# Ternary sums interleaved on GpSimd, and one weight load moved ahead of a transpose and the stores

## The chip, the cores and the metric

One Trainium2 chip, one of its cores. The metric is the device time of one execution in microseconds (us). The kernel before takes 1497.61 us (median of three runs, 1491.7 to 1498.91).

## The reference

For 64 batches of 128 rows with 512 columns, a gated linear unit with quantised down weights:

```python
scale = cond @ norm_w.T + 1.0
ms = mean(x * x, axis=-1)
h = x * (scale[:, None, :] * rsqrt(ms + 1e-6))
val, gate = split(h @ up_w.T)            # 2 x 2048 columns
h = val * gelu(gate)
hq = round(h * 127 / max|h|) / (127 / max|h|)    # per row
wq = clip(round(down_w / mean|down_w|), -1, 1) * mean|down_w|
out = hq @ wq.T + x
```

## The kernel before

The rows are worked in 16 **groups** (g) of four batches, 512 rows each. In a group the up product runs over eight **units** (u) of 256 value and 256 gate columns; a unit is seven block products of 12 matmuls each, 84 in all (a Strassen-like scheme of 2x2 blocks, hence all the sums and differences of blocks). In a unit TensorE (PE) makes V1, V2, T2, T3, T1, T4, G2 in that order. V1 and V2 come from weights that stay in `wres`; the other five come from a window `wwin` with two slots, each 1280 KB, which SyncE (SP) fills from DRAM. `load_weights(n, u)` waits on `p3_ready` until unit n - 1 (counted over all groups) is done and then loads the weights of unit u + 1 into the slot that this unit has freed. So `load_weights(g * 8, 0)` waits for unit 7 of the group before and loads unit 1's weights.

After unit 7 of group g, PE makes the down product of group g - 1 (`down(g - 1)`: seven `down_product`s, L1539), again with sums. Its first two need no sums; then it waits until `tsum_ready` has all 32 ternary sums and `qsum_ready` all 32 sums of the quantised rows. The ternary sums are made once, for all groups; the quantised ones once a group. Both are GpSimd (POOL) work: `sum_ternary` (L619 to L627, four instructions for each of eight k) and `sum_quantised(g, k)` (L636 to L642, four instructions, which wait for DVE's rounding of unit k at L1065).

POOL also prepares the next group's input: `rms` (three tiny instructions, the last at L529 gives `rstd`), `split_rows` (L562 to L572) and `split_sums` (L578). In `before` the order on POOL is `prepare(2)`, all of `sum_ternary`, then `group(2)`: `sum_quantised` 0 and 1, `rms`, and so on.

VectorE (DVE) scales the next group's input with `rstd` (`scale_tile`, L1004), in unit 2 and in unit 7, between `value1` (L1011) and `gate2` (L1016). `gate2` frees the last product (G2) of the unit on PE. ScalarE (ACT) rounds the scaled rows to f16 (`high_rows`, L694) in units 3 and 7, and the sums (`high_sums`, L702) in unit 4 and behind unit 7, once `turn_first` has landed.

SP's queue is an order written out by hand. At a group's end it holds `turn_first(g + 1, 1)` (a DMA transpose of three blocks, L381), `turn_sums(g + 1, 1)` (four blocks, L387, which waits for POOL's last `split_sums`), `load_x` (four DMAs), `store_group` (eight DMAs, L414), then `units`, whose first entries are the loads of unit 1's and unit 2's weights (L395). PE needs the result of `turn_sums` at the third product (T2, operand S2) of the next group's unit 0.

The first group works differently and group 15 ends in another way; neither is touched, but for the order of SP's entries ahead of groups 2 and 15.

Of the kernel before, what the change touches and what calls it, by code (L numbers as in the profile page):

```python
# [9 lines left out]
ALU = mybir.AluOpType  # L10
# [33 lines left out]
def bass_bitlinear_glu_kernel(  # L44
# [11 lines left out]
    KD = D // P  # L56
    NF = FF // P
    TG = 4
    NT = TG * P
    G = NBATCH // TG  # L60
    NU = NF // 2
# [13 lines left out]
    with ExitStack() as ctx:  # L75
# [3 lines left out]
        def sem(name):  # L79
            return ctx.enter_context(nc.semaphore(name))  # L80
# [93 lines left out]
        down_turned = sem("down_turned")  # L174
# [86 lines left out]
        down_ready = sem("down_ready")  # L261
        tsum_ready = sem("tsum_ready")
# [22 lines left out]
        def xpair(g, p):  # L285

            return 2 * g - 2 + p

        def turned_x(par, p, first, last):

            return hT[:, par, :, :, :, :].rearrange("p k a c n -> p (k a c) n")[:, 4 * first:4 * last,
                                                                              p * P:(p + 1) * P]
# [29 lines left out]
        def tern_block(k, r, c):  # L322

            at = (2 * k + r) * D + c * TH
            return tern[:, at:at + TH]

        def tern_t1(k):
            return tmp16[:, k * TH:(k + 1) * TH]

        def tern_t2(k):  # L330
            return tmp16[:, (NU + k) * TH:(NU + k + 1) * TH] if k < 4 else tsum2[:, (k - 4) * TH:(k - 3) * TH]

        def tern_t4(k):
            return stage16[:, (3 * NU + k) * TH:(3 * NU + k + 1) * TH]
# [17 lines left out]
        def _(sp):  # L352
# [22 lines left out]
            def turn_first(g, p, par):  # L375
                e = xpair(g, p)
                if g > 1:
                    sp.wait_ge(p3_ready, NU * g - NU)
                sp.wait_ge(lo_ready, 4 * e + 2)
                src = xs[:, 0:3, :, :].rearrange("p k a n -> p (k a n)")  # L380
                sp.dma_start_transpose(turned_x(par, p, 0, 3), src).then_inc(a_turned, 16)  # L381

            def turn_sums(g, p, par):
                e = xpair(g, p)
                sp.wait_ge(lo_ready, 4 * e + 4)
                src = xs[:, :, :, :].rearrange("p k a n -> p (k a n)")
                sp.dma_start_transpose(turned_x(par, p, 3, 7), src).then_inc(s_turned, 16)  # L387

            def load_residual(g, p):
                load_rows(xres[:, p, :, :], g, p, xres_loaded[p])  # L390
# [59 lines left out]
            def units(g, par, more):  # L450
                n = g * NU
                for u in range(NU):
                    if more or u < NU - 1:
                        load_weights(n + u, u)
                    if u in (1, 2):
                        sp.wait_ge(stored, 128 * g - 128)
                        load_residual(g - 1, u - 1)
                    if more:
                        if u in (3, 7):
                            turn_first(g + 1, u // 4, par)  # L460
                        if u == 4:
                            turn_sums(g + 1, 0, par)
                        if u == 5:
                            load_x(g + 1, 1)
# [10 lines left out]
            for u in range(NU):  # L475
                load_weights(NU + u, u)
                if u in (2, 3, 4):
                    turn_down(u - 2)
                if u == 2:
                    load_residual(0, 0)  # L480
                    load_residual(0, 1)
                if u == 3:
                    turn_first(2, 0, 0)
                if u == 4:
                    turn_sums(2, 0, 0)
                    load_x(2, 1)
                if u == 6:
                    turn_down(3)
                if u == 7:
                    turn_first(2, 1, 0)  # L490
            turn_sums(2, 1, 0)
            load_x(3, 0)
            store_group(0)
            for g in range(2, G - 2):
                units(g, (g + 1) % 2, True)
                turn_sums(g + 1, 1, (g + 1) % 2)
                load_x(g + 2, 0)
                store_group(g - 1)
            units(G - 2, 1, True)
            turn_sums(G - 1, 1, 1)  # L500
            store_group(G - 3)
            units(G - 1, 0, False)
# [8 lines left out]
        def _(pool):  # L511
# [8 lines left out]
            def rms(pair, at):  # L520

                pool.wait_ge(ssq_ready, 2 * pair + 2)
                pool.tensor_tensor(msq[:, at:at + 2], ssq[:, at:at + 2], rms_consts[:, 0, at:at + 2],
                                   ALU.mult).then_inc(msq_ready, 1)
                pool.wait_ge(msq_ready, 2 * pair + 1)
                pool.tensor_tensor(msq[:, at:at + 2], msq[:, at:at + 2], rms_consts[:, 1, at:at + 2],
                                   ALU.add).then_inc(msq_ready, 1)
                pool.wait_ge(msq_ready, 2 * pair + 2)
                pool.tensor_tensor(rstd[:, at:at + 2], msq[:, at:at + 2], rms_consts[:, 2, at:at + 2],  # L529
                                   ALU.pow).then_inc(rstd_ready, 2)  # L530
# [43 lines left out]
            def split_sums(g, p):  # L574
                e = xpair(g, p)
                for i in range(2):
                    pool.wait_ge(hi_ready, 4 * e + 3 + i)
                    pool.tensor_tensor(xs[:, 2 * i:2 * i + 2, 1, :], ssum[:, 2 * i:2 * i + 2, :],  # L578
                                       xs[:, 2 * i:2 * i + 2, 0, :], ALU.subtract).then_inc(lo_ready, 1)
# [31 lines left out]
                split_rows(g, 1)  # L611
                split_sums(g, 1)

            def sum_ternary():

                pool.wait_ge(down_turned, 16 * KD)
                pool.wait_ge(down_ready, TG)
                for k in range(NU):
                    pool.tensor_tensor(tern_t1(k), tern_block(k, 0, 1), tern_block(k, 0, 0),  # L619
                                       ALU.subtract).then_inc(tsum_ready, 1)  # L620
                    pool.wait_ge(tsum_ready, 4 * k + 1)
                    pool.tensor_tensor(tern_block(k, 0, 1), tern_block(k, 1, 1), tern_block(k, 0, 1),
                                       ALU.subtract).then_inc(tsum_ready, 1)
                    pool.tensor_tensor(tern_t2(k), tern_block(k, 1, 1), tern_t1(k),
                                       ALU.subtract).then_inc(tsum_ready, 1)
                    pool.wait_ge(tsum_ready, 4 * k + 3)
                    pool.tensor_tensor(tern_t4(k), tern_block(k, 1, 0), tern_t2(k),  # L627
                                       ALU.subtract).then_inc(tsum_ready, 1)

            def sum_quantised(g, k):  # L630

                pool.wait_ge(q_ready, g * NU + k + 1)
                if k == 0 and (not isinstance(g, int) or g > 1):
                    pool.wait_ge(d_ready, 7 * g - 7)
                before = 4 * NU * g - 4 * NU + 4 * k
                pool.tensor_tensor(q_sum(k, 0), q_block(k, 1, 0), q_block(k, 1, 1), ALU.add).then_inc(qsum_ready, 1)  # L636
                pool.wait_ge(qsum_ready, before + 1)
                pool.tensor_tensor(q_sum(k, 1), q_sum(k, 0), q_block(k, 0, 0), ALU.subtract).then_inc(qsum_ready, 1)  # L638
                pool.tensor_tensor(q_block(k, 1, 0), q_block(k, 0, 0), q_block(k, 1, 0),  # L639
                                   ALU.subtract).then_inc(qsum_ready, 1)  # L640
                pool.wait_ge(qsum_ready, before + 2)
                pool.tensor_tensor(q_sum(k, 2), q_block(k, 0, 1), q_sum(k, 1), ALU.subtract).then_inc(qsum_ready, 1)  # L642

            def group(g):

                sum_quantised(g - 1, 0)
                sum_quantised(g - 1, 1)
                rms(2 * g + 2, 0)
                sum_quantised(g - 1, 2)
                split_rows(g + 1, 0)  # L650
                sum_quantised(g - 1, 3)
                split_sums(g + 1, 0)
                sum_quantised(g - 1, 4)
                sum_quantised(g - 1, 5)
                sum_quantised(g - 1, 6)
                rms(2 * g + 3, 2)
                sum_quantised(g - 1, 7)
                split_rows(g + 1, 1)
                split_sums(g + 1, 1)

            prepare(2)
            sum_ternary()
            with pool.Fori(0, 6) as r:
                group(2 * r + 2)
                group(2 * r + 3)
            group(G - 2)
            for k in range(NU):
                sum_quantised(G - 2, k)
# [1004 lines left out]
```

## Time and profile before

| | |
|---|---|
| median of three runs | 1497.61 us |
| profiled execution, its own time | 1496.88 us |
| its span, first to last instruction | 1495.1 us |
| granted clock of TensorE, mean | 0.995 |
| busy: PE / PE weight load | 96% / 85% |
| busy: DVE / POOL / ACT | 73% / 49% / 47% |
| DMA, mean share of 16 engines | about 61% |

How to read it: busy time is a share of the span; what matters here is where PE, which is nearly always busy, isn't. "Idle before" is the time in which an engine did nothing ahead of an instruction, with the instruction or DMA that ended it. A timeline merges runs of instructions of one line into one row, with their number behind the x.

### The profile page before, as it was taken

How to read it: one execution, taken by the hardware profiler on the slowest of the kernel's cores; microseconds unless marked ns; L12 is line 12 of the kernel's file. 1: busy time of each engine (PE TensorE's matmuls, PEld its weight loads, DVE VectorE, ACT ScalarE, POOL GpSimd, SP SyncE). 2: the span in 40 equal slices, each digit the busy share in tenths (PEclk: the TensorE clock that was granted, in tenths of full speed). 3: DMA queues.
4: the chain of work that ended last, by engine and by line, in shares of the span. 5: the costliest groups of instructions: out<-in, count | busy, mean ns of one | idle time of the engine just before them, and what ended most of it. 6: DMA issues, size and time to landing. Idle time of an engine off the chain costs nothing.

```text
span 1495.1 us, 32988 instructions
## 1 busy us (share of the span) xinstructions
PE 1435.5 (96%) x12868; PEld 1264.6 (85%) x12868; DVE 1088.8 (73%) x1489; ACT 708.3 (47%) x1158; POOL 732.1 (49%) x876
## 2 busy tenths in 40 slices
PE   6898999799999999999999999999999999999997
PEld 4776887688888888888888888888888888888885
DVE  6776876586767778676777767677786767777666
ACT  6776653344535344453535445353544435354342
POOL 4674126654536455454545545464554536456340
PEclk9999999899999999999999999999999999999999
DMA  5477776357576555757666575765557666555623
GB/s 171 185 258 245 199 192 200 108 155 227 173 208 188 175 164 158 224 177 203 192 166 170 155 224 183 201 196 155 184 158 218 183 180 210 140 193 154 208 107 85
DMA packets 175574, 271.75 MB, mean 182 GB/s; under 512 B 125248, under 2 KB 125824, under 8 KB 158400
## 3 DMA queue, kind: packets, MB, share of 16 engines
q1 hardware_dynamic: 174816, 269.39, 60.8%
q8 instruction: 102, 1.67, 0.5%
q14 instruction: 48, 0.39, 0.1%
q10 hardware_dynamic: 608, 0.30, 0.1%
HBM read 212.63 MB, written 27.39 MB: 161 GB/s over the span
## 4 chain that ended last, share of the span: by engine, by line
PE 48%; issue 20%; POOL 18%; DMA 5%; SPq 4%; DVE 3%; ACT 2%; POOLq 0%; DVEq 0%; ACTq 0%
PE banks L1389 37%; PE banks L1539 8%; DMA wwin<-ws_scratch 3%; POOL stage L638 2%; POOL stage L636 2%; POOL stage L642 2%; SPq L414 2%; POOL xs L578 1%; DMA xin<-in_x_dram 1%; SPq L387 1%; POOL stage L536 1%; PE banks L1363 1%; PE banks L1528 1%; POOL tmpw L543 1%; POOL ssum L562 1%
## 5 line engine op out<-in xcount | busy, mean ns | idle before, releaser
L1389 PE MATMUL banks<-hT,wwin 128*128 128x256 f16 x7680 | 868.3, 273 | 35.9 <-DMA wwin<-ws_scratch 9.4
L1389 PEld LDWEIGHTS banks<-hT,wwin 128*128 128x128 f16 x7680 | 748.4, 98 | 133.3 <-DMA wwin<-ws_scratch 13.2
L1389 PE MATMUL banks<-hT,wres 128*128 128x256 f16 x3072 | 358.5, 273 | 2.6 <-DVE wres L995 2.6
L1389 PEld LDWEIGHTS banks<-hT,wres 128*128 128x128 f16 x3072 | 301.0, 98 | 38.5 <-DVE hT L1171 2.3
L636 POOL TENSOR_TENSOR stage<-q 128x256 f16<-128x256 f16 x112 | 87.6, 782 | 392.8 <-DVE q L1065 392.8
L1016 DVE TENSOR_TENSOR tcd<-banks,tcd 128x512 f32<-128x512 f32 x128 | 88.1, 688 | 188.1 <-PE banks L1389 188.0
L1046 DVE TENSOR_TENSOR runmax<-tcd,runmax 128x1024 f32<-128x1024 f32 x112 | 156.4, 1397 | 73.0 <-ACT tcd L759 71.3
L768 ACT ACTIVATE tcd<-tcd,unscale 128x512 f32<-128x512 f32 x128 | 92.5, 722 | 145.9 <-DVE tcd L1016 145.9
L733 ACT COPY ta<-banks 128x512 f32<-128x512 f32 x128 | 75.0, 586 | 179.7 <-PE banks L1389 179.7
L1055 DVE TENSOR_TENSOR h<-h,banks 128x1024 f32<-128x1024 f32 x128 | 154.7, 1210 | 0.0
L776 ACT ACTIVATE tcd<-banks,unscale 128x512 f32<-128x512 f32 x128 | 88.1, 688 | 128.1 <-PE banks L1389 127.6
L759 ACT ACTIVATE tcd<-h 128x1024 f32<-128x1024 f32 x112 | 118.6, 1059 | 29.4 <-DVE h L1036 29.4
L578 POOL TENSOR_TENSOR xs<-ssum,xs 128x512 f16<-128x512 f32 x60 | 68.3, 1160 | 116.5 <-ACT xs L702 116.5
L739 ACT COPY tb<-banks 128x512 f32<-128x512 f32 x128 | 74.6, 583 | 106.2 <-PE banks L1389 106.0
L1030 DVE SCALAR_TENSOR_TENSOR h<-tb,unscale,tcd 128x512 f32<-128x512 f32 x128 | 108.5, 848 | 19.6 <-DVE tb L1021 2.9
L764 ACT COPY tcd<-banks 128x512 f32<-128x512 f32 x128 | 74.9, 585 | 99.0 <-PE banks L1389 88.0
L1036 DVE SCALAR_TENSOR_TENSOR h<-ta,unscale,tcd 128x512 f32<-128x512 f32 x128 | 113.1, 884 | 3.8 <-ACT tcd L776 1.7
L1065 DVE TENSOR_SCALAR q<-h 128x1024 f16<-128x1024 f32 x120 | 89.7, 747 | 20.7 <-issue 20.5
L639 POOL TENSOR_TENSOR q<-q 128x256 f16<-128x256 f16 x112 | 104.7, 934 | 0.0
L638 POOL TENSOR_TENSOR stage<-stage,q 128x256 f16<-128x256 f16 x112 | 99.7, 890 | 8.8
L1011 DVE TENSOR_TENSOR ta<-banks,ta 128x512 f32<-128x512 f32 x128 | 87.4, 683 | 20.4 <-ACT runmax L756 13.0
L1109 DVE SCALAR_TENSOR_TENSOR xres<-banks,ctok,xres 128x256 f32<-128x256 f32 x196 | 85.3, 476 | 20.8 <-PE banks L1539 20.0
(146 smaller groups left out, 1391.0 us busy)
## 6 DMA issues: line engine op xcount, KB each, us to landing
wwin<-ws_scratch SPq DMA_DIRECT2D x120, 1280.0 KB, 5.9
xres<-in_x_dram SPq DMA_DIRECT2D x68, 256.0 KB, 6.9
out_dram<-xres SPq DMA_DIRECT2D x128, 128.0 KB, 2.5
xin<-in_x_dram SPq DMA_DIRECT2D x60, 256.0 KB, 4.2
ws_scratch<-wwin SPq DMA_DIRECT2D x8, 1280.0 KB, 5.7
stage<-in_L_cond_up_w_dram SPq DMA_DIRECT2D x16, 512.0 KB, 5.0
sc<-scale_scratch SPq DMA_DIRECT2D x60, 128.0 KB, 4.4
q<-in_L_cond_down_w_dram SPq DMA_DIRECT2D x2, 1024.0 KB, 7.5
```

What stands on the lines that cost most here:

```text
L636: pool.tensor_tensor(q_sum(k, 0), q_block(k, 1, 0), q_block(k, 1, 1), ALU.add).then_inc(qsum_ready, 1)
L638: pool.tensor_tensor(q_sum(k, 1), q_sum(k, 0), q_block(k, 0, 0), ALU.subtract).then_inc(qsum_ready, 1)
L639: pool.tensor_tensor(q_block(k, 1, 0), q_block(k, 0, 0), q_block(k, 1, 0), ALU.subtract).then_inc(qsum_ready, 1)
L759: act.activation(dst, src, ACT.Abs).then_inc(abs_ready, 1)
L768: act.activation(tc, tc, ACT.Gelu, scale=unscale[:, u, 1:2]).then_inc(gelu2_ready, 1)
L1030: dve.scalar_tensor_tensor(out=h_half(u, 1), in0=two(tb[:, :]), scalar=unscale[:, u, 0:1], in1=two(tc), op0=ALU.mult, op1=ALU.mult).then_i ...
L1036: dve.scalar_tensor_tensor(out=h_half(u, 0), in0=two(ta[:, u % 2, :]), scalar=unscale[:, u, 0:1], in1=two(td), op0=ALU.mult, op1=ALU.mult) ...
L1046: dve.tensor_tensor(rm, tcd[:, :, :], rm, ALU.max).then_inc(maxstep, 1)
L1055: dve.tensor_tensor(two(h_pair(u)), two(h_pair(u)), stat_ps.unsqueeze(1).to_broadcast([P, 2, NT]), ALU.mult).then_inc(hscaled, 1)
L1065: dve.tensor_scalar(dst[:, 2 * u * NT:(2 * u + 2) * NT], h_pair(u), ROUND, ROUND, ALU.add, ALU.subtract).then_inc(q_ready, 1)
L1389: last = pe.matmul(ps[:, jj * TH:(jj + 1) * TH], wtile(u, w, w_part, jj, k), hT[:, par, a, a_part, k, :], start=fresh and first, stop=jj = ...
L1539: last = pe.matmul(ps[:, p * TH:(p + 1) * TH], rows(k)[:, p * P:(p + 1) * P], weights(k), start=fresh and p == 0 and k == 0, stop=p == 1 a ...
```

## The change

Two edits that are independent of each other. On POOL, `sum_ternary` becomes a function of k, and group 2 calls it for each k behind `sum_quantised(1, k)` (behind the split where one stands at that k). The four instructions for a k are unchanged. The order of everything else in a group stays. The loop of 2 x 6 groups becomes group 2, a loop of 2 x 5 and one more group. On SP, the load of unit 1's weights stands ahead of `turn_sums`, `load_x` and `store_group` and not behind them.

```diff
             def units(g, par, more):
                 n = g * NU
                 for u in range(NU):
-                    if more or u < NU - 1:
+                    if u > 0 and (more or u < NU - 1):
                         load_weights(n + u, u)
...
+            load_weights(2 * NU, 0)
             turn_sums(2, 1, 0)
             load_x(3, 0)
             store_group(0)
             for g in range(2, G - 2):
                 units(g, (g + 1) % 2, True)
+                load_weights((g + 1) * NU, 0)
                 turn_sums(g + 1, 1, (g + 1) % 2)
                 load_x(g + 2, 0)
                 store_group(g - 1)
             units(G - 2, 1, True)
+            load_weights((G - 1) * NU, 0)
             turn_sums(G - 1, 1, 1)
             store_group(G - 3)
...
-            def sum_ternary():
-                pool.wait_ge(down_turned, 16 * KD)
-                pool.wait_ge(down_ready, TG)
-                for k in range(NU):
...
+            def sum_ternary(k):
+                if k == 0:
+                    pool.wait_ge(down_turned, 16 * KD)
+                    pool.wait_ge(down_ready, TG)
...
-            def group(g):
+            def group(g, first=False):
+                for k in range(NU):
+                    if k == 2:
+                        rms(2 * g + 2, 0)
+                    if k == 7:
+                        rms(2 * g + 3, 2)
+                    sum_quantised(g - 1, k)
+                    if k == 2:
+                        split_rows(g + 1, 0)
+                    if k == 3:
+                        split_sums(g + 1, 0)
+                    if first:
+                        sum_ternary(k)
                 split_rows(g + 1, 1)
                 split_sums(g + 1, 1)
 
             prepare(2)
-            sum_ternary()
-            with pool.Fori(0, 6) as r:
-                group(2 * r + 2)
+            group(2, True)
+            with pool.Fori(0, 5) as r:
                 group(2 * r + 3)
+                group(2 * r + 4)
+            group(G - 3)
             group(G - 2)
```

## Rows read from the trace of the kernel before

**Rows 1.** First line of the page.
```profile
span 1495.1 us, 32988 instructions
```

**Rows 2.** Waits, longest first: who waited for whom, us in total, times, longest.
```profile
PE banks L1389 <- DMA wwin<-ws_scratch: 9.4, 10, 2.2
PE banks L1389 <- DVE tcd L1016: 9.4, 2, 9.0
...
PEld banks L1389 <- DMA wwin<-ws_scratch: 13.2, 14, 2.5
```

**Rows 3.** Timeline of PE in group 2: start, us, what, idle before and its releaser.
```profile
272.93 2.74 PE L1389 MATMUL banks<-hT,wwin 128*128 128x256 f16 x12 [9.04 <-DVE tcd L1016]
275.47 3.89 PE L1389 MATMUL banks<-hT,wres 128*128 128x256 f16 x24
```

**Rows 4.** Windows: busy us of PE, PEld, DVE, ACT, POOL, clock, DMA, GB/s.
```profile
272.90:275.40 2.50, 2.47 (x12) 1.78 (x13) 2.37 (x3) 0.72 (x1) 1.90 (x3) 0.50 0.04 10
```

**Rows 5.** Timeline of DVE in unit 2 of group 2.
```profile
270.15 2.12 DVE L1004 SCALAR_TENSOR_TENSOR xin<-xin,rstd,sc 128x512 f32<-128x512 f32 x2 [8.68 <-POOL rstd L529]
```

**Rows 6.** Timeline of POOL: ternary sums, then group 2's first `rms`.
```profile
237.84 0.67 POOL L619 TENSOR_TENSOR tmpw<-tern 128x256 f16<-128x256 f16 x1 [7.35 <-PE banks L1528]
...
259.75 1.65 POOL L619 TENSOR_TENSOR tmpw<-tern 128x256 f16<-128x256 f16 x1
...
269.32 0.70 POOL L529 TENSOR_TENSOR rstd<-msq,rms_consts 128x2 f32<-128x2 f32 x1
```

**Rows 7.** Timeline of PE: starts of groups and of down products, two stalls.
```profile
237.53 2.78 PE L1389 MATMUL banks<-hT,wres 128*128 128x256 f16 x24
...
322.45 3.66 PE L1539 MATMUL banks<-tern,q 128*128 128x256 f16 x32
...
335.55 2.78 PE L1389 MATMUL banks<-hT,wres 128*128 128x256 f16 x24
...
409.08 3.66 PE L1539 MATMUL banks<-tern,q 128*128 128x256 f16 x32
...
434.99 6.72 PE L1389 MATMUL banks<-hT,wwin 128*128 128x256 f16 x60 [0.86 <-DMA wwin<-ws_scratch]
...
1184.42 4.10 PE L1389 MATMUL banks<-hT,wwin 128*128 128x256 f16 x36 [1.74 <-ACT tb L739]
...
1371.84 3.66 PE L1539 MATMUL banks<-tern,q 128*128 128x256 f16 x32
...
1458.30 3.66 PE L1539 MATMUL banks<-tern,q 128*128 128x256 f16 x32
```

**Rows 8.** Timeline of SP's queue at the end of group 3.
```profile
410.85 1.46 SPq L381 DMA_TRANSPOSE hT<-xs  x1
417.63 1.99 SPq L387 DMA_TRANSPOSE hT<-xs  x1
...
427.75 4.12 SPq L395 DMA_DIRECT2D wwin<-ws_scratch  x2
```

**Rows 9.** Timeline of POOL in group 3: `split_sums` of unit 4, `split_rows` of unit 7.
```profile
379.06 2.28 POOL L578 TENSOR_TENSOR xs<-ssum,xs 128x512 f16<-128x512 f32 x2 [5.24 <-ACT xs L702]
...
407.18 0.73 POOL L562 TENSOR_TENSOR ssum<-xin 128x256 f32<-128x256 f32 x1 [1.29 <-DVE xin L1004]
```

**Rows 10.** Costliest groups of the page: POOL's slowest kind of sum.
```profile
L639 POOL TENSOR_TENSOR q<-q 128x256 f16<-128x256 f16 x112 | 104.7, 934 | 0.0
```

**Rows 11.** L387 in the stretch of 410 to 420 us: issue to landing.
```profile
DMA to landing us min/median/max: 4.8/4.8/4.8
```

**Rows 12.** SP's queue in the first group, and L387's landing from 130 to 135 us.
```profile
130.91 0.35 SPq L395 DMA_DIRECT2D wwin<-ws_scratch  x1
133.53 5.92 SPq L387 DMA_TRANSPOSE hT<-xs  x1
...
DMA to landing us min/median/max: 9.6/9.6/9.6
```

**Rows 13.** DMA issues of the page: KB each, median us to landing.
```profile
wwin<-ws_scratch SPq DMA_DIRECT2D x120, 1280.0 KB, 5.9
```

More of the change, by code:

```diff
@@ L612, in prepare @@
                 split_sums(g, 1)
-            def sum_ternary():
-                pool.wait_ge(down_turned, 16 * KD)
-                pool.wait_ge(down_ready, TG)
-                for k in range(NU):
[L619 to L628, printed above, removed]
+            def sum_ternary(k):
+                if k == 0:
+                    pool.wait_ge(down_turned, 16 * KD)
+                    pool.wait_ge(down_ready, TG)
+                pool.tensor_tensor(tern_t1(k), tern_block(k, 0, 1), tern_block(k, 0, 0),
+                                   ALU.subtract).then_inc(tsum_ready, 1)
+                pool.wait_ge(tsum_ready, 4 * k + 1)
+                pool.tensor_tensor(tern_block(k, 0, 1), tern_block(k, 1, 1), tern_block(k, 0, 1),
+                                   ALU.subtract).then_inc(tsum_ready, 1)
+                pool.tensor_tensor(tern_t2(k), tern_block(k, 1, 1), tern_t1(k),
+                                   ALU.subtract).then_inc(tsum_ready, 1)
+                pool.wait_ge(tsum_ready, 4 * k + 3)
+                pool.tensor_tensor(tern_t4(k), tern_block(k, 1, 0), tern_t2(k),
+                                   ALU.subtract).then_inc(tsum_ready, 1)
             def sum_quantised(g, k):
@@ L642, in sum_quantised @@
                 pool.tensor_tensor(q_sum(k, 2), q_block(k, 0, 1), q_sum(k, 1), ALU.subtract).then_inc(qsum_ready, 1)
-            def group(g):
[L646 to L657, printed above, removed]
+            def group(g, first=False):
[11 more added lines that the diff above has]
+                        sum_ternary(k)
                 split_rows(g + 1, 1)
```

## The prediction

> **What bounds the kernel now.** I read the page first [rows 1]. PE is busy nearly all of the span and the chain that ended last runs mostly over its matmuls, so only PE's own idle time can be won. The waits of PE name two things that the diff touches [rows 2]: the weight loads, and one long wait for DVE's L1016. The other waits of PE lie in the first group, which the change leaves alone.
>
> The long wait is in unit 2 of group 2 [rows 3]. DVE stood ahead of `scale_tile` for 8.68 us [rows 5], for the `rstd` that POOL finished at 270.02, because the 32 ternary sums and two quantised blocks lie ahead of it in POOL's order [rows 6]. The reader is to see a chain of three engines in which none but POOL works.
>
> The loads I sized by the distances of the down products [rows 7]. The last, group 15, has no stall: 1458.30 - 1371.84 = 86.46 us. The down product and what goes with it takes 335.55 - 322.45 = 13.10, so eight units take 73.36, one 9.17, and its first 24 of 84 matmuls 2.62. Twelve groups, 3 to 14, take 1371.84 - 322.45 = 1049.39 us; twelve times 86.46 is 1037.52, so 11.87 us are lost in them.
>
> **The change part by part: the ternary sums.** Eight units of group 2 took 322.45 - 237.53 = 84.92 us, 11.56 more than 73.36 [rows 7]. That is more than the 9.04 of idle time. The rest is the clock: behind the pause the 12 matmuls of G2 took 2.54 us to the next row, against 12/84 of 9.17 = 1.31, and the next 24 took longer than 2.62 too [rows 3]; the granted clock of those 2.5 us is 0.50, that is 1.2 and not 2.4 GHz [rows 4]. So the stall is worth 11.5 us if all of it goes.
>
> Does it go? `rms` will stand behind two pairs of blocks. The first pair starts at about 240, when DVE has rounded unit 0 of group 1's rows; the second waits for the round of unit 1, near 250. Two blocks and `rms` more give 250 + 3.4 + 3.1 + 1.3 = 257.8, ahead of 261.5, where DVE was ready for the tile (270.15 - 8.68) [rows 5]. So it goes, with 3.7 us to spare.
>
> But POOL has the same work with less room at the end of group 2. No instruction is added; 32 are moved. Group 3 is the pattern for a group without stall, shifted by 335.55 - 237.53 = 98.02 us. There POOL's `split_sums` of unit 4 ends at 381.34 and `split_rows` of unit 7 starts at 407.18 [rows 9]; in group 2 that is 283.3 and 309.2. Between them now lie four quantised blocks (k = 4 to 7), five ternary ones (k = 3 to 7) and `rms`; the block of k = 3 is done before. A block of four, back to back beside a working DVE, costs (259.75 - 237.84)/7 = 3.13 us [rows 6]. Nine of them and 1.3 for `rms` end at 283.3 + 28.2 + 1.3 = 312.8: `split_rows` is late by 3.6 us. The bounds: at 0.67 an instruction, the quickest of these [rows 6], there is no lateness; at 0.934, the mean of the slowest kind [rows 10], the run ends at 318.3, late by 9.1.
>
> What is late next: `turn_first` follows the start of `split_rows` by 3.67 us, `turn_sums` comes 6.78 behind it, and lands 4.8 later [rows 8, 9, 11], 15.25 in all. In group 2 it would land at 309.2 + 15.3 = 324.4, and PE wants it for the third product of group 3, at 237.53 + 73.36 + 13.10 + 2.62 = 326.6. So 2.2 us are hidden, and 3.6 late costs 1.4. I take 2.0, since DVE in unit 7 may also wait some tenths for the second `rms`. The down product itself asks for the sums at 310.9 + 3.5 = 314.4, behind 312.8. This part gives 11.5 - 2.0 = 9.5 us; 11.5 at the one bound. At the other bound, PE waits 3.9 in the down product and the transposes land at 318.3 + 15.3 = 333.6, 7.0 after 326.6: 4.5 us are left.
>
> The Trainium skill (GPSIMD Engine Reference, Key points) says that GpSimd shares its SBUF interfaces with VectorE, so that the two get in each other's way when the latter has two SBUF inputs or a two-port mode. That speaks against the longer unbroken run on POOL; the trace agrees in that like instructions take 0.67 and 1.65 us [rows 6].
>
> **The weight load.** Nothing is added; one DMA of 1280 KB moves ahead of `turn_sums`, four DMAs of `load_x` and eight stores. Before, at the end of group 3, it is issued at 427.75 [rows 8], and PE waits for it in unit 1 until 434.99 [rows 7]. In the changed kernel it stands behind `turn_first`, so at 410.85 + 1.46 = 412.3, after the end of unit 7 (409.08), so its own wait is already met and nothing is queued behind it for long. It has 22 us to land in, and takes 5.9 [rows 13]. The wait goes for good; the next load (unit 2's) still goes at the end of unit 0, and `load_x` and the stores lose only 0.4 us of issue time.
>
> The worth: of the 11.87 us lost, 1.74 are a wait for ACT in group 13 [rows 7], which stays; there and in one more group some tenths more belong to the same late input rows. I take 0.6, which leaves 9.5. The waits give the bounds [rows 2]: 9.4 less the 2.2 of group 1, which the change doesn't touch, is 7.2; the weight-load side, 13.2 less 2.5, is 10.7.
>
> The cost: `turn_sums` now has the load ahead of it. The trace has one such case [rows 12]: a load at 130.91, the transpose 2.6 us behind; it sat 5.92 us in the queue and landed after 9.6. Here the transpose comes 417.63 - 412.3 = 5.3 us behind, when a load is 0.6 us from landing by its median. Its own issue ends only at 419.62, so I take no delay; and 4.8 us of landing ends at 422.4, against PE's want at 409.08 + 13.10 + 2.62 = 424.8, so that 2.4 us are hidden in each group.
>
> The Trainium skill (DMA: Bandwidth & Descriptors, Queues, rings and completion order) says that each DMA engine takes one queue's descriptors in ring order, so bytes put ahead are moved ahead. This is the rule that speaks against the edit; the one case [rows 12] agrees with it. By it alone, with the transposes wholly behind a load of 5.9 us, they would land at 412.3 + 5.9 + 4.8 = 423.0, still ahead of 424.8, and the sum stays.
>
> The sum: 9.5 + 9.5 = 19.0 us off the profiled execution's 1496.88 gives 1477.9. That execution lies 0.7 below the median of the runs shown, so against the median it is the same within what the runs scatter.
>
> **The rivals.** *Transposes behind the load.* If `turn_sums` lands 9.6 us after its issue at all group ends, as in the one case, it comes at 427.2, 2.4 us after PE wants it. Thirteen groups (3 to 15) lose 31 us and win 19: 1496.9 - 19.0 + 31 = 1509, slower. It decides from a landing of 4.8 + 2.4 + 19/13 = 8.7 us on. Against it: 5.3 us of lead where that case had 2.6 and a store in flight too. *POOL falls further behind.* At the slow bound the first edit gives 4.5: 1482.9. For it: POOL's sums are slowest right behind DVE's rounding. Against it: the run of 28 instructions at 3.13 a block has that in it. *The load is won and given back.* If the transposes land 3.2 us late at each group end, 0.8 a group, 10 us, is lost: 1487.9. *The weight load does nothing*, since the wait only names it: then 1487.4 too; against it, its issue at 427.75 and median landing of 5.9 give 433.7, close to where PE goes on.
>
> **How the numbers follow.** Both edits as worked out: 0.68, with its own range 1474 to 1481. POOL further behind: 0.12. The second edit without gain, by either way: 0.13. Slower by the transposes: 0.04. The rest, 0.03, is better than forecast by the late input rows going too: 11.87 in place of 9.5, 1475.5. The range holds all but the last of the bad cases and half of the 0.13: 1473 to 1487. What a measurement can tell from no change is about 0.5%, 7.5 us. Faster by more: 0.68 + 0.12 + 0.13 less a little for the edges, 0.92; within: 0.04; slower: 0.04.
>
> **What would show it.** Right: no idle time of PE in unit 2 of group 2, clock 1.00 there; the eight units 73.4 us; a wait of 1 to 3 us near 326 for the transposes (or, at the bound, in the down product); down products 86.5 apart, but for one or two late inputs; L395 of unit 1 issued 1.5 us behind L381. Wrong: L387 at group ends landing after more than 7 us, with PE waiting in unit 0's third product; or idle time at L1539 in the first down product with sums.

## The result, and the profile after

The changed kernel takes 1480.17 us (median of six runs, 1478.37 to 1489.61) against 1496.86 us of the kernel before, measured beside it: ratio 0.9913, 95% interval 0.9885 to 0.9941. A second series of it gave 1481.71, ratio 0.9906 (0.9891 to 0.9921). Forecast were 1477.9 and a range of 1473 to 1487. By the ratios, which take in all executions, that is a gain of 13 to 14 us (by the medians 14 to 17) where 19 were forecast, and the two edits share it quite otherwise.

The profiled execution is one of the two longer ones of the six, 1489.6 us with a span of 1487.8; the other four lie between 1478.4 and 1480.3. Its group 2 starts at 242.50 and not at 237.53 [rows 7], 5 us lost in the first two groups, ahead of what the change touches. I therefore measure from the start of group 2 on. Line numbers have moved: L1389 is now L1393, L1539 is L1543, L1004 is L1008, L529 is L532, L562 is L565. First PE's timeline of the changed kernel (start, us, what, count, idle before and its releaser), which answers to [rows 3, 7]:

```profile
242.50 2.78 PE L1393 MATMUL banks<-hT,wres 128*128 128x256 f16 x24
...
317.73 1.48 PE L1393 MATMUL banks<-hT,wwin 128*128 128x256 f16 x12 [2.79 <-DVE tcd L1020]
319.05 3.66 PE L1543 MATMUL banks<-tern,q 128*128 128x256 f16 x32
...
339.77 8.39 PE L1393 MATMUL banks<-hT,wwin 128*128 128x256 f16 x60 [4.84 <-DMA hT<-xs]
...
412.22 3.66 PE L1543 MATMUL banks<-tern,q 128*128 128x256 f16 x32
...
1178.43 4.10 PE L1393 MATMUL banks<-hT,wwin 128*128 128x256 f16 x36 [0.79 <-ACT tb L743]
...
1364.53 3.66 PE L1543 MATMUL banks<-tern,q 128*128 128x256 f16 x32
...
1450.98 3.66 PE L1543 MATMUL banks<-tern,q 128*128 128x256 f16 x32
```

The reader is to see three things. The 9.04 us in unit 2 of group 2 are gone. In their place stand 2.79 in unit 7 and 4.84 in group 3. And no row has a wait for `wwin` any more behind group 1; the one that stands at 1178.43 is the late input rows.

In numbers: the eight units of group 2 take 319.05 - 242.50 = 76.55 us, before 84.92, and 73.36 without a wait. From there to the next down product it is 412.22 - 319.05 = 93.17 us, before 86.63. So the first edit won 8.37 and lost 6.54 one group later. From 412.22 to 1364.53 are eleven groups in 952.31 us, before 1371.84 - 409.08 = 962.76, so 10.45 us are won. Of these 0.95 are a shorter wait for late input rows in group 13 (0.79, before 1.74) and 9.5 the second edit's. With the 4.97 of the start this makes +4.97 - 8.37 + 6.54 - 10.45 = -7.31, and the spans differ by 7.3.

Windows of the same execution (busy us of PE, PEld, DVE, ACT, POOL, clock, DMA, GB/s), to set beside [rows 4]:

```profile
334.90:339.70 4.80, 0.03 (x1) 0.00 (x0) 0.69 (x1) 0.00 (x0) 3.07 (x5) 1.00 0.70 125
339.70:345.00 5.30, 5.23 (x33) 4.05 (x34) 0.00 (x0) 1.17 (x2) 0.00 (x0) 0.68 0.96 263
```

Behind the pause of 4.8 us the clock falls for a while, 0.68 on the mean of 5.3 us, and the 60 matmuls take 8.39 us where 6.72 is their time.

Now where the waits come from, by POOL's timeline, which answers to [rows 6, 9]:

```profile
244.58 0.67 POOL L639 TENSOR_TENSOR stage<-q 128x256 f16<-128x256 f16 x1 [9.29 <-DVE q L1069]
...
254.03 0.67 POOL L639 TENSOR_TENSOR stage<-q 128x256 f16<-128x256 f16 x1 [4.04 <-DVE q L1069]
...
260.02 0.70 POOL L532 TENSOR_TENSOR rstd<-msq,rms_consts 128x2 f32<-128x2 f32 x1
...
288.11 0.67 POOL L622 TENSOR_TENSOR tmpw<-tern 128x256 f16<-128x256 f16 x1
...
313.50 0.20 POOL L526 TENSOR_TENSOR msq<-ssq,rms_consts 128x2 f32<-128x2 f32 x1
...
314.12 0.70 POOL L532 TENSOR_TENSOR rstd<-msq,rms_consts 128x2 f32<-128x2 f32 x1
...
321.96 1.79 POOL L565 TENSOR_TENSOR ssum<-xin 128x256 f32<-128x256 f32 x1
```

At the start of the group POOL waits 9.29 and 4.04 us for DVE's roundings. The first `rstd` is ready at 260.7, early enough. Then POOL works without a gap from 288.11 on: seven blocks of four in 25.39 us, 3.63 each. The prediction had taken 3.13, from 28 instructions between 237.84 and 259.75 of the kernel before. The two stretches side by side (same columns as above), the kernel before first:

```profile
237.84:259.75 21.91, 21.91 (x203) 19.63 (x202) 14.86 (x18) 10.25 (x17) 20.81 (x28) 1.00 0.72 228
```

```profile
288.11:313.50 25.39, 25.34 (x233) 22.46 (x232) 20.71 (x22) 13.14 (x21) 24.53 (x29) 1.00 0.67 208
```

DVE is busy for 14.86 of 21.91 us in the one, 68%, and for 20.71 of 25.39 in the other, 82%. The second `rstd` is ready at 314.82 and DVE waits for it; `split_rows` starts at 321.96, that is 79.46 behind the start of the group, where the pattern of group 3 asks for 407.18 - 335.55 = 71.63 [rows 7, 9]. SP's queue, answering to [rows 8]:

```profile
326.70 1.47 SPq L381 DMA_TRANSPOSE hT<-xs  x1
328.22 0.89 SPq L395 DMA_DIRECT2D wwin<-ws_scratch  x1
335.46 1.77 SPq L387 DMA_TRANSPOSE hT<-xs  x1
...
414.00 1.46 SPq L381 DMA_TRANSPOSE hT<-xs  x1
415.51 0.91 SPq L395 DMA_DIRECT2D wwin<-ws_scratch  x1
420.82 2.24 SPq L387 DMA_TRANSPOSE hT<-xs  x1
```

The load stands 1.5 us behind the first transpose, as worked out. At 414 `turn_sums` follows 6.8 us behind `turn_first`, as before; at 326.70 it is 8.8. It lands 4.3 us after 335.46, at 339.8, and PE goes on at 339.77.

### The profile page after: what moved, and what is told of

Read it like the earlier page. It is cut to its first block, busy times and chain, and to the rows that moved or that the text cites. A ratio compares the mean times of both kernels' runs of the same rounds, so it can differ in the third digit from the quotient of the medians.

```text
span 1487.8 us, 32909 instructions
## 1 busy us (share of the span) xinstructions
PE 1437.3 (97%) x12868; PEld 1268.1 (85%) x12868; DVE 1089.1 (73%) x1489; ACT 707.8 (48%) x1158; POOL 736.0 (49%) x876
## 4 chain that ended last, share of the span: by engine, by line
PE 83%; POOL 8%; issue 3%; DVE 2%; DMA 2%; ACT 2%; SPq 0%; DVEq 0%; POOLq 0%; ACTq 0%
PE banks L1393 70%; PE banks L1543 11%; PE banks L1367 1%; POOL stage L539 1%; PE banks L1532 1%; DMA hT<-xs 1%; POOL tmpw L546 1%; DMA wwin<-ws_scratch 1%; POOL tmpw L556 1%; POOL xs L581 1%; POOL stage L550 1%; DVE h L1059 1%; POOL tmpw L553 1%; POOL ssum L565 0%; DMA xres<-in_x_dram 0%
## 5 line engine op out<-in xcount | busy, mean ns | idle before, releaser
L1393 PE MATMUL banks<-hT,wwin 128*128 128x256 f16 x7680 | 871.8, 274 | 26.0 <-ACT ta L737 8.6
L1393 PEld LDWEIGHTS banks<-hT,wwin 128*128 128x128 f16 x7680 | 751.5, 98 | 122.0 <-issue 8.6
L1393 PE MATMUL banks<-hT,wres 128*128 128x256 f16 x3072 | 358.2, 273 | 2.6 <-DVE wres L999 2.6
L1393 PEld LDWEIGHTS banks<-hT,wres 128*128 128x128 f16 x3072 | 300.7, 98 | 38.2 <-DVE hT L1175 2.3
```

What stands on the lines that cost most here:

```text
L1393: last = pe.matmul(ps[:, jj * TH:(jj + 1) * TH], wtile(u, w, w_part, jj, k), hT[:, par, a, a_part, k, :], start=fresh and first, stop=jj = ...
```

## The experiments

Times are medians of four to twelve executions, ratios are to the kernel before in the same series. "Parent" is the kernel that an experiment's edit is made in; where the blocks are placed by hand, that is the kernel of this name below.

**The changed kernel again** (no edit).

> The changed kernel once more, unaltered, for a second profile and more times. Theory (T): GpSimd's run of ternary and quantised blocks at the end of group 2 ends late, at 3.6 us a block, so that DVE waits about 2.8 us for the second rms in unit 7 and TensorE about 4.8 us for the transposes in group 3, with some 1.7 us at half clock behind it; groups 3 to 15 are 86.5 us apart. These three should stand again within some tenths, whatever the total. Rival (R): the 4.8 us is a chance of that one execution (its first two groups were 5 us longer as well); then this profile has less than 2 us there, and lies near 1480 us.

1481.71 us, 0.9906 (0.9891 to 0.9921). PE's timeline:

```profile
315.20 2.16 PE L1393 MATMUL banks<-hT,wwin 128*128 128x256 f16 x12 [3.16 <-DVE tcd L1020]
317.16 4.69 PE L1543 MATMUL banks<-tern,q 128*128 128x256 f16 x32
...
334.64 6.72 PE L1393 MATMUL banks<-hT,wwin 128*128 128x256 f16 x60 [0.57 <-DMA hT<-xs]
...
405.42 3.66 PE L1543 MATMUL banks<-tern,q 128*128 128x256 f16 x32
```

The wait in unit 7 stands again. The wait for the transposes is 0.57 and not 4.84, so half of my expectation failed, and the rival was right about the 4.8 us. Two things differ. Here `turn_first` landed in 3.7 us (5.1 in the first profile) and `turn_sums` came 6.8 behind it (8.8 in the first). And here the clock fell behind the wait of unit 7 (the down product's 32 matmuls took 4.69 and not 3.66 us), so that PE came to group 3 later. Down product to down product is 88.26 us, 1.8 more than without a wait; with 77.33 for the eight units of group 2, the first edit's leftover is 5.8 us here, and 9.9 in the first profile. That size varies from run to run; that something is left doesn't.

**The first edit alone.**

```diff
-                    if u > 0 and (more or u < NU - 1):
+                    if more or u < NU - 1:
                         load_weights(n + u, u)
...
-                load_weights((g + 1) * NU, 0)
                 turn_sums(g + 1, 1, (g + 1) % 2)
...
```

> The first edit alone: ternary sums pair by pair, the weight load where it was. T: it wins the 11.5 us of unit 2 and gives back 2.8 in unit 7 and some 6 in group 3, so about 2 to 4 us in all: ratio to before 0.997 to 0.999. The unit-1 waits of groups 4 to 14 stay. The landing of the first transposes at the end of group 2 tells whether the load behind them slowed them (5.1 us in the changed kernel, 3.7 as a rule): without the load, 3.7, and 1.4 us less of the wait. R (prediction): it wins 9.5 us, ratio 0.9935.

1493.72 us, ratio 0.9985 (0.9975 to 0.9995): 2.2 us, and not the 9.5 of the prediction. The profile shows one loss more:

```profile
313.06 2.58 PE L1390 MATMUL banks<-hT,wwin 128*128 128x256 f16 x12 [3.14 <-DVE tcd L1017]
...
332.49 6.72 PE L1390 MATMUL banks<-hT,wwin 128*128 128x256 f16 x60 [0.56 <-DMA hT<-xs]
...
345.08 9.50 PE L1390 MATMUL banks<-hT,wwin 128*128 128x256 f16 x60 [3.25 <-DMA wwin<-ws_scratch]
```

With the old order on SP, late transposes push back everything behind them: the weight load of unit 1 goes out at 338.30 and PE waits 3.25 us for it, with a slow clock behind (9.50 for 6.72). In this execution, at 1497.38 us one of the two longest of twelve, groups 2 and 3 together win nothing: from the start of group 2 at 237.70 to the down product at 409.47 it is 171.77 us, before 171.55. The median says 2.2. The second edit takes that wait away, so that the two are not independent, though the totals (2.2 and 10.2 alone, 13 to 14 together) are too near each other's intervals to show it. Without the load behind it `turn_first` landed in 3.7 us, but so it did in the second profile of the changed kernel with the load; the 5.1 isn't shown to be the load's doing.

**The second edit alone.**

```diff
-                    if more or u < NU - 1:
+                    if u > 0 and (more or u < NU - 1):
                         load_weights(n + u, u)
...
+                load_weights((g + 1) * NU, 0)
                 turn_sums(g + 1, 1, (g + 1) % 2)
...
```

> The second edit alone: weight load moved, ternary sums in one block as before. T: all waits in unit 1 of groups 3 to 14 are gone, 9 to 10 us, ratio 0.9935; the 9.0 us stall in unit 2 of group 2 stays. R: the transposes are held by the load and the gain is under 5 us.

1485.39 us, 0.9932 (0.9918 to 0.9946), 10.2 us. PE's waits for the weights behind group 1 are gone, and the stall of unit 2 stands as it was:

```profile
271.12 2.74 PE L1392 MATMUL banks<-hT,wwin 128*128 128x256 f16 x12 [9.11 <-DVE tcd L1019]
```

The changed kernel lies 3.7 us under this one (1481.71, same series), so that is what the first edit adds to the second.

**The ternary blocks placed by hand.** The same 32 instructions and the changed queue of SP; only the order in group 2 differs. It is written out in a function that takes the place of `group(2, True)`.

```diff
+            def group_two():
+
+                sum_ternary(0)
+                sum_ternary(1)
+                sum_quantised(1, 0)
+                sum_ternary(2)
+                sum_ternary(3)
+                sum_quantised(1, 1)
+                rms(6, 0)
+                sum_ternary(4)
+                sum_quantised(1, 2)
+                split_rows(3, 0)
+                sum_ternary(5)
+                sum_quantised(1, 3)
+                split_sums(3, 0)
+                sum_ternary(6)
+                sum_quantised(1, 4)
+                sum_ternary(7)
+                sum_quantised(1, 5)
...
-            group(2, True)
+            group_two()
```

> The changed kernel with the ternary blocks placed by hand in group 2: 0 and 1 before the first quantised block, 2 and 3 before the second, 4 behind the first rms, 5 behind the split of unit 3, 6 and 7 between the quantised blocks 4 and 5. T: the same 32 instructions in the gaps in which GpSimd waited in the changed kernel (9.3 and 4.0 us); no wait in unit 2, none in unit 7, none for the transposes: 9 to 10 us less than the changed kernel, near 1470, ratio to before 0.982. R (the sums hurt DVE wherever they stand): no more than 3 us less than the changed kernel.

1476.02 us, ratio 0.9858 (0.9841 to 0.9875): some 20 us under the kernel before, 6 to 7 under the changed one and 9.4 under the second edit alone. The 6 to 7 are less than the 9 to 10 expected, which went by the long profiled execution. No wait of PE over 0.3 us is left in groups 2 and 3. POOL:

```profile
237.98 0.67 POOL L622 TENSOR_TENSOR tmpw<-tern 128x256 f16<-128x256 f16 x1 [7.56 <-PE banks L1555]
...
255.82 0.19 POOL L526 TENSOR_TENSOR msq<-ssq,rms_consts 128x2 f32<-128x2 f32 x1
...
283.28 0.67 POOL L622 TENSOR_TENSOR tmpw<-tern 128x256 f16<-128x256 f16 x1
...
300.96 0.19 POOL L526 TENSOR_TENSOR msq<-ssq,rms_consts 128x2 f32<-128x2 f32 x1
...
309.38 0.73 POOL L565 TENSOR_TENSOR ssum<-xin 128x256 f32<-128x256 f32 x1 [1.29 <-DVE xin L1031]
```

Six blocks at the start of the group take 17.84 us, 2.97 each. Five in units 5 and 6 take 17.68, 3.54 each. The second run ends ahead of DVE's rounding of unit 7, and `split_rows` again waits for DVE by 1.29 us, as in [rows 9]. The expectation counted too much room: of the 9.29 us that POOL waits in the changed kernel all but 2.1 lie ahead of the group's start at 242.50, and here the first ternary sum, which waits for PE, starts 0.3 us behind the group's start (237.98, group 2 starts at 237.67). The rest of the room is the 4.04 us, further waits in units 2 to 4, and that a quantised block can stand back: its first reader is the down product. When `split_sums` of unit 4 is done, 45.6 us behind the group's start in both kernels, six ternary blocks are made here and three in the changed kernel.

**The second rms two blocks earlier**, in the changed kernel.

```diff
-                    if k == 7:
+                    if k == (6 if first else 7):
                         rms(2 * g + 3, 2)
```

> The changed kernel, but in group 2 the second rms stands ahead of the quantised block 6 and not ahead of block 7, two blocks (about 6 us) earlier. T (what binds is where GpSimd's whole run of blocks ends): DVE's 2.8 to 3.2 us wait in unit 7 goes, but TensorE then reaches group 3 earlier and waits that much longer for the transposes, whose chain starts with the end of the run: total within 1.5 us of the changed kernel, near 1481. R (the unit-7 wait is a cost of its own, as is the clock behind it): 3 us or more less, near 1477.

1482.65 us, 0.9902 (0.9883 to 0.9921): no difference from the changed kernel. PE's timeline:

```profile
318.38 0.61 PE L1543 MATMUL banks<-tmpw,stage 128*128 128x256 f16 x4 [3.17 <-POOL stage L630]
...
332.74 8.39 PE L1393 MATMUL banks<-hT,wwin 128*128 128x256 f16 x60 [1.96 <-DMA hT<-xs]
```

The wait of unit 7 is gone, and 3.17 us stand in the down product instead, for the last ternary block, and 1.96 behind it for the transposes. What binds is the end of POOL's run, whichever of its readers waits first.

**The load behind the transposes**, with the blocks placed by hand.

```diff
-                load_weights((g + 1) * NU, 0)
                 turn_sums(g + 1, 1, (g + 1) % 2)
+                load_weights((g + 1) * NU, 0)
                 load_x(g + 2, 0)
...
```

> The kernel with the ternary blocks placed by hand, with unit 1's weight load behind turn_sums and not ahead of it, still ahead of load_x and the stores. T (what matters is only that it is ahead of the twelve DMAs of load_x and the stores, and the load ahead of the transposes costs nothing): the same within 1 us. R (the load ahead holds up the transposes in part): turn_sums lands 0.5 to 1 us sooner on the mean, without effect on the total as long as 2 us of it are hidden; if the total falls by over 3 us, the load did cost.

1490.98 us, 0.9965 (0.995 to 0.9981): 15 us slower than its parent. Both theories failed. The transposes land as they did (median 4.3 us in both). PE waits at the last product of unit 0, in five groups, every second one, 1.9 to 2.3 us each and 10.6 in all, with a slow clock behind some of them; SP's queue and DVE's timeline at the first of them:

```profile
406.36 2.02 SPq L387 DMA_TRANSPOSE hT<-xs  x1
408.42 0.89 SPq L395 DMA_DIRECT2D wwin<-ws_scratch  x1
```

```profile
412.01 0.23 DVE L1111 TENSOR_SCALAR ctok<-mtok,wmean 128x4 f32<-128x4 f32 x1
419.01 0.69 DVE L1092 TENSOR_SCALAR q<-h 128x1024 f16<-128x1024 f32 x1 [6.78 <-issue]
```

"issue" is idle time in which DVE waited for nothing that the profile shows. It lies where DVE's loop of two groups jumps back. The views of waits of DVE, of the parent and of this kernel:

```profile
DVE q L1092 <- issue: 20.9, 5, 4.6
```

```profile
DVE q L1092 <- issue: 33.8, 5, 6.9
```

Five pauses of 4.2 us on the mean became five of 6.8, and what goes beyond about 4 is PE's to wait. The profile also shows what moves in such a pause. Its list of DMA queues has one named "instruction". It reads, in 413 to 414 us of the parent and in 416 to 417 us of this kernel (packets, MB, share of 16 engines):

```profile
q14 instruction: 1, 0.01, 2.8%
```

```profile
q14 instruction: 1, 0.01, 3.1%
```

The pause starts at 412.2 in both. All five pauses are alike: one packet of this queue is moved, 1.7 to 2.3 us after the start in the parent and 4.3 to 4.5 in this kernel, and DVE goes on 2.2 to 2.4 us behind it in both. So the longer pause is a packet that comes some 2.5 us later.

**The load in front of both transposes**, with the blocks placed by hand.

```diff
+                        if u == 7:
+                            load_weights(n + NU, 0)
                         if u in (3, 7):
                             turn_first(g + 1, u // 4, par)
...
-                load_weights((g + 1) * NU, 0)
                 turn_sums(g + 1, 1, (g + 1) % 2)
...
```

> The kernel with the ternary blocks placed by hand, with unit 1's weight load one place further ahead, in front of turn_first. It then goes at the end of unit 7, 1.7 us ahead of turn_first. T (a transpose right behind a load is held until the load has landed): turn_first lands 6 to 9 us after its issue and not 3.7, turn_sums 2 to 5 us later, so that TensorE waits 0 to 3 us in unit 0 of groups 3 to 15: 10 to 35 us slower. R (transposes share the engines evenly): turn_first lands within 5 us and the total is within 2 us.

1481.74 us, 0.9898 (0.9882 to 0.9915), about 6 us slower than its parent; expected were 10 to 35. L381's issue to landing in this kernel, over all 30, and PE's waits for it:

```profile
DMA to landing us min/median/max: 3.7/4.4/7.7
```

```profile
PE banks L1416 <- DMA hT<-xs: 2.9, 4, 1.0
```

The parent's longest landing is 4.7. At the group ends from group 2 on, where the load stands 1.6 us ahead, `turn_first` lands in 5.7 to 7.7 us, against 3.7 to 4.0 in the parent: it is held up by 2 to 4 us, and ACT passes that on to `turn_sums`. So the fear of the first rival is real at 1.6 us of distance, though it costs some 6 us and not 31. At 5.3 us nothing of it is seen: `turn_sums` at the group ends lands in 4.3 to 5.6 us with the load ahead of it in the parent, and in 4.2 to 5.1 with the load behind it.

**The input rows ahead of unit 6's weights**, with the blocks placed by hand.

```diff
+                    if more and u == 5:
+                        load_x(g + 1, 1)
                     if u > 0 and (more or u < NU - 1):
                         load_weights(n + u, u)
...
-                        if u == 5:
-                            load_x(g + 1, 1)
```

> The kernel with the ternary blocks placed by hand, with the second input load of a group (load_x in unit 5) ahead of unit 6's weight load. T: the input rows land in 4 to 5 us and not in 7 to 11, the two waits for ScalarE's tb near 820 and 1170 us (1.5 and 1.2 us) go, and the weight load behind is 3 us later, which its 9 us of room take: 1 to 4 us less. R: the weight load for unit 6 then comes too late, with waits at the wwin products of unit 6 in each group, several us slower.

1478.57 us, 0.9877 (0.9861 to 0.9894), not told apart from its parent. In group 3 the input rows land in 3.9 and not 7.6 us, and both of PE's waits for them behind group 1 go, but PE now waits seven times for weights, 5.3 us in all. A wait was exchanged for another.

**DVE's loop written out**, with the load behind the transposes and with it ahead, both with the blocks placed by hand.

```diff
-            with dve.Fori(0, 6) as r:
+            for r in range(6):
                 group(2 * r + 2, True)
```

> The kernel of the load behind turn_sums, with DVE's loop over two groups written out, so that DVE has no jump back. T (what cost 13 us there is that DVE, at its loop's jump back, gets no instruction for 6 to 7 us and not 4, because the load and the input rows are in flight just then; TensorE then waits 2 us in unit 0 and its clock falls): DVE's idle time without a releaser ahead of the rounding (33.8 us in five cases) goes, as do the five waits at the last product of unit 0, and the time is near that of the hand-placed kernel, 1474 to 1478. R (the load behind turn_sums costs by itself, by late input rows): it stays near 1490.

> The hand-placed kernel with the load ahead of turn_sums, and DVE's loop written out. T: the same five pauses of 4 us (20.9 in all) go, but they were hidden there, so the total stays within 2 us of 1476. R (written out code costs elsewhere, or the pauses were not wholly hidden): over 2 us of difference.

1474.62 us, 0.9846 (0.9826 to 0.9866), and 1475.52 us, 0.9856 (0.9832 to 0.988). Behind the transposes, the same instructions without the jump are 16 us faster, and equal to the best. At the same place of the first of the two:

```profile
409.53 0.23 DVE L1111 TENSOR_SCALAR ctok<-mtok,wmean 128x4 f32<-128x4 f32 x1
409.67 0.69 DVE L1092 TENSOR_SCALAR q<-h 128x1024 f16<-128x1024 f32 x1
```

There is no pause. The instruction queue over the whole profile, of the kernel with the load behind the transposes and of the same with the loop written out:

```profile
q14 instruction: 49, 0.39, 0.1%
```

```profile
q14 instruction: 33, 0.27, 0.1%
```

That is sixteen packets fewer for five jumps fewer. With the load ahead of the transposes the pauses of 4 us were hidden, and writing the loop out changes nothing.

## Why the prediction came out as it did

*What bounds, and the worth of the two waits.* Right. The stall of unit 2 went with its slow clock, and the loads' 9.5 us were 10.2 alone and 9.5 in the profile. One reading was too broad: not all other waits of PE lie in the first group, the one for late input rows is in group 13, as the prediction itself says further down.

*The first edit, "A block of four, back to back beside a working DVE, costs 3.13 us".* This is the term that failed. The rate was read from units 0 to 2, where the hand-placed kernel has 2.97; in units 5 to 7 a block costs 3.54 to 3.63. Nine blocks at 0.5 more are 4.5 us, and `split_rows` was 7.8 us late where I had 3.6 and a bound of 9.1. The right rows were in the trace of the kernel before, group 3's own quantised blocks in units 5 to 7:

```profile
393.07 0.67 POOL L636 TENSOR_TENSOR stage<-q 128x256 f16<-128x256 f16 x1 [4.26 <-DVE q L1065]
...
396.69 0.19 POOL L523 TENSOR_TENSOR msq<-ssq,rms_consts 128x2 f32<-128x2 f32 x1
```

That is 3.62 for this block; the next takes the same, and the two ahead of it 3.75 each. Nine blocks at 3.62 to 3.75 put `split_rows` 8.0 to 9.2 us late. "Beside a working DVE" held in both places, but not to the same degree: where DVE is busy for 61% and 68% of the time a block costs 2.97 and 3.13, where it is busy for 82%, in the changed and in the hand-placed kernel, 3.63 and 3.54. That DVE's share is the cause was not tested apart from the place.

*"DVE in unit 7 may also wait some tenths for the second `rms`."* It was 2.6 us, and 2.8 to 3.2 for PE. Same term: seven blocks of 3.63 and not 3.13 are 3.5 us.

*What is late next.* Right in its order (second `rms`, `split_rows`, `turn_first`, `turn_sums`, third product), short in its sum: 15.25 us from `split_rows` to the landing were 17.8 in the first profile, and the clock's fall behind the new waits had no term at all. That had been the lesson of the first stall. By profiles the first edit's leftover is 5.8 to 9.9 us and not 2.0. So two of the prediction's own signs of being right failed: the eight units took 76.55 and 77.33 us and not 73.4, and the wait for the transposes was 4.84 and 0.57 us and not 1 to 3.

*The two edits as independent.* They aren't wholly: the late transposes also delay what stands behind them in SP's queue, and there the weight load stood.

*The forecast of the total.* The range held the time, with 13 to 14 us of the 19 that were forecast, and that is in part luck. The first edit was given 9.5 us and bounds of 4.5 and 11.5. It won 2.2 alone and 3.7 beside the second edit by the medians, 1.8 and 6.0 by the two profiles of the changed kernel. The range reached far enough up because it allowed for failures of the second edit, which didn't come. The rival "POOL falls further behind", to which I gave 0.12, has the right mechanism and nearly the right lateness (9.1 us, measured 7.8), but leaves 4.5 us to the first edit, more than the medians do: it too had no term for the wait in unit 7 and for the clock.

*Transposes behind the load.* Rightly left unlikely: `turn_sums` lands in 4.2 to 5.6 us in the hand-placed kernel from group 2 on, where 8.7 would have been needed. Moved closer, the load does hold `turn_first` up, for 6 us of the whole.

## What to carry to other kernels

Work that is moved from one block into "the gaps" must be laid against the gaps: here the room was in the first half of the group, and the even spread put five of the eight blocks behind it, where POOL had none to spare. A schedule that asks of each block when it is needed won 6 us more with the same instructions. Take the price of an instruction from the place where it will run. And a pause that is fully hidden, like DVE's 4 us at its loop's end, belongs in the list of what a moved DMA may lay bare.

## What the runs showed of the hardware

DVE's jump back in its loop is a pause without instructions, of 3.9 to 4.65 us in nine profiles. With the weight load issued 3.8 us ahead of it (408.42 to 412.24) it was 6.5 to 6.9; in the parent the load goes out at 401.06, 7.4 us sooner, and the pause is 4.2 on the mean. In each of these pauses one packet of an instruction queue is moved, and DVE goes on 2.2 to 2.4 us behind it; with the load close ahead that packet comes some 2.5 us later. With the loop written out the pause is gone, and 16 us with it. That the packet holds the instructions DVE waits for, and that it stands behind the load's bytes, fits all of this but is an inference. Whether the clock falls behind a wait of 3 us isn't the same in all runs: behind 2.79 us it stayed at 1.00 in the first profile of the changed kernel, behind 3.16 us in the second it was 0.69 and 0.78 over the next 6.8 us.
